# First gather stage of a two-layer graph network: eight of 702 tiles fetched row by row from SP's queue

## The chip, the cores and the metric

The kernel runs on one core of a Trainium2 chip. The metric is the device time of one execution in microseconds (us), lower is better. Engines are called as in the profile: PE (matrix engine), DVE (vector), ACT (scalar), POOL (GpSimd), SP (the queue that issues most of the plain DMAs).

## The reference

N = 6250 nodes of D = 256 features, E = 100000 edges. Layer 0 adds a graph convolution, a linear attention and a mixture of experts; layer 1 has the same three parts in another form. The change touches only the first of them, the sum over the edges' sources:

```
xn = _layernorm(x, axis=-1)
src, dst = (edge_index[0], edge_index[1])
agg = jax.ops.segment_sum(x[src], dst, num_segments=x.shape[0])      # x is xn here
h = agg + x
h1 = h @ W1 + b1
...
qkv = (x @ w_qkv).reshape(B, N, 3, HEADS, hd)                        # the linear attention beside it
```

`dst` is sorted and `src` is random, so each edge needs one row of 1 KB from anywhere in xn.

## The kernel before

Everything is written out by hand: five instruction streams (one for each engine and SP) and semaphores between them. The stage in question is `Phase("g1")`. Before it, xn has been written to HBM as `xn_d`. In the stage, the edges are cut in tiles of 128. The first HT = 80 tiles are counted instead of gathered (lines 1045 to 1065 and 1250 to 1270). The other 702 tiles are gathered: POOL issues one indirect DMA for each (line 883), which puts 128 rows of xn_d in one of 24 slots of `got`. Two tiles make a group; there are 351 groups. PE multiplies both tiles of a group with 0/1 matrices `hot` (line 1282), which adds the rows of one target node, and DVE adds the result to a ring in SBUF (line 1095). POOL may refill a pair of slots once PE has done the group GB = 12 groups back (line 880).

The order of work on each engine comes from `timeline`: a list of steps, and for each kind of work the steps at which it starts and its lag. Tile k is gathered at step k. Group g is summed by PE at step 2g + 11. Beside the groups, on the same steps:

- QKV, 25 blocks of 250 nodes, every 11 steps from step 42: SP loads the block's rows of xn (`load_xn`, line 808, by the helper at line 104, in two pieces of 112 and 13 partitions), DVE scales them (line 1114, 6 steps later), PE uses them (line 1267 at 7 steps, line 1295 at 8), projects (1305, 1314), and SP stores the query features (`store_q`, line 816, 23 steps later, after DVE's line 1125).
- `load_rest` (line 844), once, at step 76: 8 small weight pieces, the edge attributes, the weights of the next parts, three vectors whose elements lie apart in HBM (line 859), and 8 pieces of `w1b` (line 864), all from SP.
- ATT, 50 tiles of the attention's output, every 7 steps from step 333: SP loads `qt`, `xa`, `x0` and stores the result. UPS, 25 blocks of the next projection: SP loads `own` and stores `h`.

SP works strictly in order, so a wait in its stream holds everything behind it. The lines that a reader needs most:

```
GROUPS = every(1, 2, NGL)
QKV = every(HP + 2, 11, NB)
def load_xn(i):
    xrs.wait(e, i - 2, "t1")
    heavy.wait(e, i - 2, "sums")
    xn_in.start_rows(e, xn[:, i % 2, :, :], spread(xn_d[0:N, :])[:, 2 * i:2 * i + 2, :], i % 2)
def store_q(i):
    feat.wait(e, i, "q")
timeline(LAST_STEP, ..., (QKV, [(load_xn, 0), (store_q, 23)]), ..., ([QKV[0] + 34], [(load_rest, 0)]))
```

Of the kernel before, what the change touches and what calls it, by code (L numbers as in the profile page):

```python
# [24 lines left out]
I32 = mybir.dt.int32  # L25
# [4 lines left out]
ds = bass.ds  # L30

N, D, E = 6250, 256, 100000
P = 128
TN = 125
BN = 2 * TN
NB = N // BN
# [5 lines left out]
NG = NTILE // 2  # L42
# [27 lines left out]
HT, HEAVY, PER = 80, 80, 50  # L70
# [69 lines left out]
def gps_kernel(nc, A, out):  # L140
# [41 lines left out]
    def scratch(name, shape, dt=F32):  # L182
        return nc.dram_tensor(name, shape, dt).ap()
# [12 lines left out]
    with top:  # L196
# [23 lines left out]
        gin_bias = layer0.enter_context(nc.sbuf_tensor("gin_bias", [P, HC], F32))  # L220
        hid = layer0.enter_context(nc.sbuf_tensor("gin_hid", [P, 2, HC, BN], F32))
        tables = top.enter_context(ExitStack())
        base_i = tables.enter_context(nc.sbuf_tensor("base_i", [1, NG], I32))
        rel = tables.enter_context(nc.sbuf_tensor("rel_all", [P, NG, 2], F32))
        dstf = tables.enter_context(nc.sbuf_tensor("dst_all", [P, RR * ST], F32))

# [3 lines left out]
        xn_d = scratch("xn_d", (2 * N, D))  # L230
# [20 lines left out]
        with nc.Block() as block:  # L251
            @block.gpsimd
            def _(e):
                e.memset(ident[:, :], 0.0).then_inc(s_const, 1)
                e.iota(iota[:, :], pattern=[[1, P]], base=0, channel_multiplier=0,
                       allow_small_or_imprecise_dtypes=True).then_inc(s_const, 1)
                e.memset(ones[:, :], 1.0).then_inc(s_const, 1)
                e.memset(neg_half[:, :], -0.5).then_inc(s_const, 1)
                e.wait_ge(s_const, 1)
                e.affine_select(out=ident[:, :], in_=ident[:, :], compare_op=ALU.not_equal, fill=1.0, base=0,  # L260
                                pattern=[[-1, P]], channel_multiplier=1).then_inc(s_const, 1)
                e.wait_ge(s_const, 5)
# [218 lines left out]
        with Phase("p3f") as ph:  # L481
# [4 lines left out]
            got = ph.sb("got", [P, D])  # L486
# [90 lines left out]
        def load_chunk(e, emb, n, sem):  # L577

            for at, rows, runs in chunk_rows(n):
                e.dma_start(emb[at:at + rows, 0:runs * K1],  # L580
                            A["edge_attr_10"][(n * P + at) * P:(n * P + at) * P + (rows - 1) * P + runs, :]
                            .rearrange("(r q) f -> r (q f)", q=runs)).then_inc(sem, 16)

        def copies(n):

            return max(1, P // n)

        def one_hot(e, to, offsets, w=WIN):
# [28 lines left out]
        with Phase("g1") as ph:  # L617
            GB, HR, SR, LEAD, AR = 12, 7, 2, 10, 4
            got = ph.sb("got", [P, 2 * GB, D])
# [25 lines left out]
            wqkv = ph.sb("wqkv", [P, DC, 3 * D])  # L645
# [18 lines left out]
            qt = ph.sb("qt", [P, AR, DC, TN])  # L664
# [31 lines left out]
            tallied = ph.steps("tallied", "add")  # L696
            heavy = ph.steps("heavy", "sums")
            joined = ph.steps("joined", "add")
            landed = ph.landing("got", GB, 2)
            ready = ph.steps("ready", "hot")  # L700
            summed = ph.steps("summed", "sums")
            own_in = ph.landing("own", SR, 2)
# [15 lines left out]
            proj = ph.steps("proj", "kv0", "kv1", "q")  # L718
# [33 lines left out]
            NL, NGL = NTILE - HT, NG - HP  # L752
            TILES = range(NL)
            GROUPS = every(1, 2, NGL)
            COUNT = every(0, 1, HP)
            QKV = every(HP + 2, 11, NB)
            MIX = [QKV[-1] + 27]
            ATT = every(MIX[0], 7, NT)
            WTS = every(QKV[-1] + 23, 6, ST)
            UPS = []  # L760
# [7 lines left out]
            LAST_STEP = max(NL + LEAD + 8, UPS[-1] + 22, ATT[-1] + 40, WTS[-1] + 8)  # L768
# [5 lines left out]
            def bank_of(q):  # L774
                return q % 3 if q in AFTER else q % 2
# [7 lines left out]
            def out_at(i):  # L783
                return (7, 0) if i >= ALONE else (3, 250)

            LAST_IN = [max((k for k in range(q) if bank_of(k) == bank_of(q)), default=-1) for q in range(-(-NGL // 2))]

            def sums_at(g):
                return ps[:, bank_of(g // 2), g % 2 * D:(g % 2 + 1) * D]

            with nc.Block() as block:
                @block.sync
                def _(e):
# [71 lines left out]
                    def load_edges(i):  # L865
                        rcopy.wait(e, ST - 1, "T")
                        load_chunk(e, emb, 0, e_in)
                    timeline(LAST_STEP, ([u - 10 for u in UPS], [(load_own, 0)]), ([WTS[-1] + 8], [(load_edges, 0)]),
                             (QKV, [(load_xn, 0), (store_q, 23)]), (ATT, [(store_att, 33), (load_x0, 3), (load_xa, -3), (load_qt, -3)]),
                             (UPS[:-2], [(store_h, 16)]), ([QKV[0] + 34], [(load_rest, 0)]))  # L870
                    e.wait_ge(s_tables, 2 * 16)
                    for u in range(AR):
                        xp_out.wait(e, u, (NT - 1 - u) // AR)
# [3 lines left out]
                @block.gpsimd  # L877
                def _(e):
                    def gather(k):
                        if k % 2 == 0:  # L880
                            summed.wait(e, k // 2 - GB, "sums")
                            e.sem_inc(s_held["Pool"], 1)
                        landed.start(e.indirect_dma_start(got[:, k % (2 * GB), :], None, xn_d[0:N, :],  # L883
                                                          bass.IndirectOffsetOnAxis(ap=idx[:, HT + k:HT + k + 1], axis=0)),
                                     k // 2 % GB)

                    timeline(LAST_STEP, (TILES, [(gather, 0)]))
# [97 lines left out]
                def _(e):  # L985
# [264 lines left out]
                def _(e):  # L1250
# [19 lines left out]

                    def sums(g):
                        w = WINS[g + HP]
                        landed.wait(e, g % GB, g // GB)
                        ready.wait(e, g, "hot")
                        added.wait(e, 2 * LAST_IN[g // 2] + 1, "add")
                        if g // 2 in AFTER and bank_of(g // 2) == 2:
                            scaled.wait(e, 0, "wr")
                        r = copies(w)
                        for c in range(DC):
                            to = sums_at(g)[:, c * r * w:(c + 1) * r * w].rearrange("p (r w) -> p r w", r=r)  # L1280
                            for j in range(2):
                                mm = e.matmul(to, got[:, 2 * (g % GB) + j, c * P:(c + 1) * P],  # L1282
                                              hot[:, g % HR, j, 0:w].unsqueeze(1).broadcast_to([P, r, w]),
                                              start=(j == 0), stop=(j == 1))
                        summed.done(mm, "sums")
# [126 lines left out]
                    def project_up(q):  # L1412
                        def stage(i):
# [4 lines left out]
                            for k in range(2):  # L1418
# [90 lines left out]
        with Phase("p5") as ph:  # L1509
# [44 lines left out]
            row = ph.sb("row", [TN, 1])  # L1554
# [39 lines left out]
            LAST_STEP = due + 1  # L1594
# [347 lines left out]
        with Phase("p6") as ph:  # L1942
# [7 lines left out]
            to = ph.sb("to", [P, YB, 2], I32)  # L1950
# [7 lines left out]
            ids = ph.steps("ids", "goes", "to")  # L1958
# [14 lines left out]
            LAST_STEP = NJ + 12  # L1973
# [210 lines left out]
        with Phase("p8f") as ph:  # L2184
# [4 lines left out]
            got = ph.sb("got", [P, 2, D])  # L2189
# [156 lines left out]
        with Phase("g2") as ph:  # L2346
            GB, HR, LEAD, FIRST = 13, 7, 5, 0
            XI, XB, XR, FR = 5, 4, 8, 4
            ring = ph.sb("ring", [P, SL, RING1 + WIN])
            got = ph.sb("got", [P, 2 * GB, D])  # L2350
# [44 lines left out]
            landed = ph.landing("got", GB, 2)  # L2395
# [10 lines left out]
            summed = ph.steps("summed", "sums")  # L2406
# [7 lines left out]
            proj = ph.steps("proj", "k", "v")  # L2414
# [19 lines left out]
            GROUPS = every(FIRST, 1, NG)  # L2434
# [16 lines left out]
            LAST_STEP = P9[-1] + 26  # L2451
# [420 lines left out]
        with Phase("p11") as ph:  # L2872
# [18 lines left out]
            at = DC + 4 * NE1  # L2891
# [17 lines left out]
            sums = ph.steps("sums", "bias", "z")  # L2909
# [233 lines left out]
```

## Time and profile before

| what | value |
|---|---|
| median of 3 runs | 3398.73 us (3393.67 to 3401.86) |
| the profiled execution's own time | 3394.2 us |
| its span, first to last instruction | 3392.6 us |
| busy share of the span | PE 82%, POOL 53%, DVE 50%, ACT 43% |
| first gather, line 883 on POOL | at 58.7 us |
| last gather | at 1139.1 us |
| last sum over a gathered group, line 1282 on PE | at 1156.1 us |
| mean granted clock of PE | 0.909 |

Spans and times of the trace are counted from the span's start. The stage takes the first third of the kernel. "Idle before" is the time that an engine's datapath stood still before an instruction, and the name after the arrow is what ended it; "issue" stands where the profile shows nothing that was waited for.

### The profile page before, as it was taken

What the parts mean: (1) busy time and instruction counts of PE and PEld (TensorE: products, weight loads), DVE (VectorE), ACT (ScalarE), POOL (GpSimd) and SP (SyncE); (2) the same over time, 40 slices, a digit from 0 to 9 for tenths busy, and PEclk for the clock granted to TensorE, in tenths of its full rate; (3) what the DMA queues carried; (4) which work ended last, traced back from release to release, by engine and by line L of the source; (5) the groups of instructions that cost most, each with busy time, mean ns of one, the idle gap of its engine ahead of it and who ended that gap; (6) DMA issues with size and microseconds to landing.
All of it is one profiled execution on the core that took longest, in us unless ns stands there. A gap on an engine that the chain in (4) does not pass through costs nothing. (4 is left out here: it accounts for less than half of the span.)

```text
span 3392.6 us, 53187 instructions
## 1 busy us (share of the span) xinstructions
PE 2795.0 (82%) x14911; PEld 2337.6 (69%) x14911; DVE 1699.2 (50%) x5384; ACT 1444.9 (43%) x4052; POOL 1790.7 (53%) x1939
## 2 busy tenths in 40 slices
PE   1788888888778799699965888888787787779998
PEld 1677667777767788588863666566566676668887
DVE  5532222576556556735543545555455565553333
ACT  4022221253222255335555757677546664532221
POOL 5566666665666335536656666666666666610000
PEclk9899888999899999899987989898878888889999
DMA  7254344666555377435544343333345554442222
GB/s 217 82 163 119 117 120 121 199 184 187 166 182 179 114 221 233 150 108 165 162 131 140 107 115 107 113 108 112 101 120 161 149 147 129 136 128 73 73 73 63
DMA packets 292630, 464.33 MB, mean 137 GB/s; under 512 B 89497, under 2 KB 224578, under 8 KB 291260
## 3 DMA queue, kind: packets, MB, share of 16 engines
q1 hardware_dynamic: 210710, 238.37, 23.9%
q0 software_dynamic: 81216, 221.98, 22.5%
q8 instruction: 116, 1.90, 0.2%
q14 instruction: 156, 1.28, 0.1%
q10 hardware_dynamic: 432, 0.79, 0.1%
HBM read 349.16 MB, written 111.83 MB: 136 GB/s over the span
## 5 line engine op out<-in xcount | busy, mean ns | idle before, releaser
L2543 POOL DMA_INDIRECT g_got<-xm_d,idx x782 | 760.3, 972 | 461.2 <-issue 206.1
L883 POOL DMA_INDIRECT g_got<-xn_d,idx x702 | 678.4, 966 | 418.7 <-issue 201.5
L2174 PE MATMUL ps<-g_hotw,g_got 128*128 128x128 f32 (+11 forms) x3128 | 473.6, 302 | 182.8 <-DVE g_hot L590 59.2
L2174 PEld LDWEIGHTS ps<-g_hotw,g_got 128*128 128x128 f32 x3128 | 447.2, 213 | 245.6 <-issue 208.9
L1282 PEld LDWEIGHTS ps<-g_hot,g_got 128*128 128x128 f32 x2808 | 382.4, 205 | 110.7 <-issue 105.6
L1282 PE MATMUL ps<-g_hot,g_got 128*128 128x120 f32 (+4 forms) x2808 | 403.6, 289 | 63.1 <-issue 54.6
L2592 ACT ACTIVATE g_hotw<-g_hot,g_wr 128x16 f32<-128x16 f32 (+8 forms) x1308 | 299.5, 309 | 47.7 <-DVE g_hot L590 34.0
L1467 POOL TENSOR_TENSOR p_ln_rs<-p_ln_pre,neg_half 125x2 f32<-125x2 f32 x50 | 35.2, 703 | 474.5 <-DVE p_ln_pre L1462 474.5
L2678 DVE TENSOR_TENSOR g_ring<-g_ring,ps 128x84 f32 (+10 forms) x391 | 132.5, 339 | 181.8 <-remote 90.3
L1421 PE MATMUL ps<-g_hT,g_w 128*128 128x250 f32 x800 | 206.7, 401 | 16.0 <-issue 14.0
L2814 PE MATMUL ps<-g_half 128*125 128x512 f32 x400 | 198.8, 641 | 5.5 <-issue 5.2
L2089 POOL DMA_INDIRECT z_d<-p_yj,p_to x108 | 128.0, 1185 | 140.9 <-DVE p_to L2122 121.6
L2066 PE MATMUL ps<-gin_hid,p_wj 128*128 128x256 f32 x864 | 197.7, 382 | 0.9 <-DVE p_wj L2112 0.8
L1095 DVE TENSOR_TENSOR g_ring<-g_ring,ps 128x40 f32 (+9 forms) x351 | 72.9, 208 | 247.9 <-remote 123.6
L1707 PE MATMUL ps<-gin_w,gin_hid 128*125 128x256 f32 x800 | 188.0, 384 | 9.1 <-POOL p_before L1769 9.1
L3019 ACT ACTIVATE p_hid<-ps,p_b 128x250 f32<-128x250 f32 x200 | 82.8, 466 | 251.7 <-PE ps L2980 251.7
L1421 PEld LDWEIGHTS ps<-g_hT,g_w 128*128 128x128 f32 x800 | 157.7, 205 | 40.2 <-issue 20.1
L2066 PEld LDWEIGHTS ps<-gin_hid,p_wj 128*128 128x128 f32 x864 | 165.3, 192 | 24.3 <-DVE p_wj L2112 1.2
L2980 PE MATMUL ps<-p_f3T,p_w 128*128 128x250 f32 x800 | 175.6, 376 | 3.4 <-DMA p_w<-in_L_ffn_W 3.4
L2998 PE MATMUL ps<-p_w,p_hid 128*125 128x256 f32 x800 | 176.8, 379 | 0.0
L1707 PEld LDWEIGHTS ps<-gin_w,gin_hid 128*125 128x125 f32 x800 | 147.5, 189 | 29.7 <-issue 9.5
L2980 PEld LDWEIGHTS ps<-p_f3T,p_w 128*128 128x128 f32 x800 | 151.8, 190 | 23.2 <-issue 3.4
(385 smaller groups left out, 5079.3 us busy)
## 6 DMA issues: line engine op xcount, KB each, us to landing
h_d<-gin_hid SPq DMA_DIRECT2D x23, 1000.0 KB
gin_hid<-h_d SPq DMA_DIRECT2D x23, 1000.0 KB
job_in<-jobs_d SPq DMA_DIRECT2D x54, 258.0 KB
g_got<-xm_d,idx POOLq DMA_INDIRECT x782
g_got<-xn_d,idx POOLq DMA_INDIRECT x702
p_z<-z_d SPq DMA_DIRECT2D x50, 224.0 KB
q_d<-g_qo SPq DMA_DIRECT2D x25, 250.0 KB
g_xa<-xn_d SPq DMA_DIRECT2D x50, 125.0 KB
```

The lines of the kernel that those rows point to most:

```text
L883: landed.start(e.indirect_dma_start(got[:, k % (2 * GB), :], None, xn_d[0:N, :], bass.IndirectOffsetOnAxis(ap=idx[:, HT + k:HT + k + 1], a ...
L1282: mm = e.matmul(to, got[:, 2 * (g % GB) + j, c * P:(c + 1) * P], hot[:, g % HR, j, 0:w].unsqueeze(1).broadcast_to([P, r, w]), start=(j == ...
L1421: mm = e.matmul(ps[:, 5 + n % 2, k * BN:(k + 1) * BN], w1[:, c, f:f + P], hT[:, i % 2, c, :], start=(c == 0), stop=(c == DC - 1))
L1707: mm = e.matmul(ps[0:TN, i % 2, t * D:(t + 1) * D], hid[:, slot(i), c, t * TN:(t + 1) * TN], w2[:, c, :], start=(c == 0), stop=(c == HC - 1))
L2066: mm = e.matmul(ps[:, 2 * k + u, o * JOB:(o + 1) * JOB], w[:, c, o * P:(o + 1) * P], src[:, u, c, :], start=(c == 0), stop=(c == DC - 1))
L2174: mm = e.matmul(to, rows[j][:, c * P:(c + 1) * P], hotw[:, j, c * w:4 * w].unsqueeze(1).broadcast_to([P, r, n]), start=(j == 0), stop=(j = ...
L2543: landed.start(e.indirect_dma_start(got[:, 2 * (g % GB) + j, :], None, xm_d[0:N, :], bass.IndirectOffsetOnAxis(ap=idx[:, 2 * g + j:2 * g + ...
L2592: ins = e.activation(hotw[:, u, 1, m * w:(m + 1) * w], hot[:, u, 1, 0:w], ACT.Copy, scale=chunk(n)[:, k, m:m + 1])
L2678: added.done(e.tensor_tensor(to, to, sums_of(bank_of(g)[0], w, bank_of(g)[1]), ALU.add), "add")
L2814: mm = e.matmul(ps[0:TN, bank, :], kT[:, i % 2, c, :], wkv[:, c, at:at + INNER], start=(c == 0), stop=(c == DC - 1))
L2980: mm = e.matmul(ps[:, q, m * BN:(m + 1) * BN], w1[:, k, c, f * P:(f + 1) * P], f3T[:, u, :, c * TN:(c + 1) * TN], start=(c == 0), stop=(c ...
L2998: mm = e.matmul(ps[0:TN, 4 + u, t * D:(t + 1) * D], hid[:, u, k, f, t * TN:(t + 1) * TN], w2[:, k, f, :], start=(j == 0), stop=(j == 2 * F ...
```

## The change

Eight tiles are no longer gathered by POOL: the second tile of groups 33, 65, 97, 129, 209, 251, 293 and 335. SP fetches their 128 rows one at a time, each by a DMA of 1 KB whose HBM address comes from a register. Sixteen row numbers at a time are loaded into registers from a piece of `src` in SBUF (partition 32 of the tensor that held `base_i`). The first four tiles go to columns of `qt`, which the attention uses later; the other four go to the projection weights `wqkv` after their last use. The rows are spread over SP's steps: tiles 0 to 3 two rows a step from steps 4, 68, 132 and 196; tiles 4 to 7 three rows in two steps from steps 333, 417, 501 and 585. PE waits for the rows by two semaphores more (`far0`, `far1`), 10 steps or more after the last row's step.

```diff
             landed = ph.landing("got", GB)
+            s_ids, s_far = ph.sem("ids"), [ph.sem(f"far{u}") for u in range(2)]
...
+            READ = 16
+            FETCH = [[4 + 64 * n + p // 2 for p in range(P)] for n in range(4)]
+            FETCH += [[QKV[-1] + 28 + 84 * n + 2 * (p // 3) - (p % 3 == 0) for p in range(P)] for n in range(4)]
+            SIDE = [-(-(at[-1] + 10 - LEAD - 1) // 2) for at in FETCH]
...
+                    def fetch(n):
+                        def stage(p):
+                            if p == 0:
+                                e.wait_ge(s_ids, 16 * (n + 1))
+                                if n == OLD:
+                                    proj.wait(e, NB - 1, "q")
+                                elif 3 <= n < OLD:
+                                    summed.wait(e, SIDE[n - 3], "sums")
+                            if p % READ == 0:
+                                e.reg_load(numbers, ids[0:1, n % 3 * P + p:n % 3 * P + p + READ])
+                            row = e.snap(numbers[p % READ], min_val=0, max_val=N - 1)
+                            e.dma_start(apart(n)[p:p + 1, :], xn_d[ds(row, 1), :]).then_inc(s_far[n % 2], 16)
+                        return stage
...
-                             (UPS[:-2], [(store_h, 16)]), ([QKV[0] + 34], [(load_rest, 0)]))
+                             (UPS[:-2], [(store_h, 16)]), ([QKV[0] + 34], [(load_rest, 0)]),
+                             (every(0, 1, LAST_STEP), [(fetches, 0)]))
...
                         if k % 2 == 0:
                             summed.wait(e, k // 2 - GB, "sums")
                             e.sem_inc(s_held["Pool"], 1)
+                        if k % 2 and k // 2 in SIDE:
+                            return
...
-                        landed.wait(e, g % GB, g // GB)
+                        e.wait_ge(landed.sems[g % GB], 16 * arrivals[g])
+                        if g in SIDE:
+                            n = SIDE.index(g)
+                            e.wait_ge(s_far[n % 2], 16 * P * (n // 2 + 1))
```

In the built program POOL's row of gathers goes from 702 to 694. SP's stream in the stage gets 1024 row DMAs, each with one instruction of register arithmetic ahead of it (ISA), 64 loads of row numbers (TENSOR_LOAD) and 8 loads of `src`. The first place is SP's stream from the end of `load_rest` to `load_xn` of block 4. Before:

```order
L861 DMA g_w2r<-in_L_gnn_fc_w 128x64
L864 DMA g_w1b<-in_L_gnn_fc_w 10x64 x8
L104 DMA g_xn<-xn_d 112x512
L104 DMA g_xn<-xn_d 13x512
L816 DMA q_d<-g_qo 128x500
L104 DMA g_xn<-xn_d 112x512
L104 DMA g_xn<-xn_d 13x512
```

Now (lines of the changed file; the last rows before `load_xn`):

```order
L905 DMA g_qt<-xn_d 1x256
L903 TENSOR_LOAD base_i
L904 ISA
L905 DMA g_qt<-xn_d 1x256
L904 ISA
L905 DMA g_qt<-xn_d 1x256
L904 ISA
L905 DMA g_qt<-xn_d 1x256
L904 ISA
L905 DMA g_qt<-xn_d 1x256
L104 DMA g_xn<-xn_d 112x512
L104 DMA g_xn<-xn_d 13x512
```

Between the last piece of `w1b` and `load_xn` of block 4 there now stand 20 row DMAs with their arithmetic and 2 TENSOR_LOADs; the same 22 rows a block stand between each two later `load_xn` until step 259.

The second place is PE's stream at the first of the eight groups, number 33. Before:

```order
L1282 MATMUL ps<-g_hot,g_got 128x120 x3
L1327 MATMUL ps<-g_v,g_k 128x160 [waits g1_accd,g1_acts,g1_feat]
L1327 MATMUL ps<-g_v,g_k 128x160 x3
L1282 MATMUL ps<-g_hot,g_got 128x120 [waits g1_added,g1_ready,g1_got9]
L1282 MATMUL ps<-g_hot,g_got 128x120 x3
```

Now:

```order
L1379 MATMUL ps<-g_v,g_k 128x160 [waits g1_accd,g1_acts,g1_feat]
L1379 MATMUL ps<-g_v,g_k 128x160 x3
L1334 MATMUL ps<-g_hot,g_got 128x120 [waits g1_ready,g1_added,g1_far0,g1_got9]
L1334 MATMUL ps<-g_hot,g_qt 128x120
L1334 MATMUL ps<-g_hot,g_got 128x120
L1334 MATMUL ps<-g_hot,g_qt 128x120
```

The matmuls stay in number and place; the group waits for one semaphore more.

## Rows read from the trace of the kernel before

**Rows 1.** The page's costliest groups: xcount | busy, mean ns of one | idle before, releaser
```profile
L883 POOL DMA_INDIRECT g_got<-xn_d,idx x702 | 678.4, 966 | 418.7 <-issue 201.5
L1282 PE MATMUL ps<-g_hot,g_got 128*128 128x120 f32 (+4 forms) x2808 | 403.6, 289 | 63.1 <-issue 54.6
```
**Rows 2.** Windows of the stage: PE, PEld, DVE, ACT, POOL busy, PE clock, DMA share, GB/s
```profile
150.00:565.00 415.00, 355.71 (x1969) 286.00 (x1969) 109.10 (x435) 83.84 (x220) 267.21 (x277) 0.90 0.44 127
565.00:1140.00 575.00, 473.18 (x2785) 416.88 (x2783) 339.69 (x964) 173.36 (x421) 354.24 (x369) 0.92 0.59 180
```
**Rows 3.** Tile g_got from 94 to 1157 us: what ended the idle time
```profile
  issue: 338.9, 854
  PE ps L1282: 109.5, 61
  remote: 107.6, 52
  DVE g_hot L590: 7.1, 1
  ACT g_rq L916: 0.3, 1
```
**Rows 4.** Timelines of POOL and PE: start, us, engine line op [idle before]
```profile
97.42 0.95 POOL L883 DMA_INDIRECT g_got<-xn_d,idx  x1 [8.39 <-PE ps L1282]
...
1139.15 0.95 POOL L883 DMA_INDIRECT g_got<-xn_d,idx  x1 [0.30 <-issue]
...
1155.37 1.02 PE L1282 MATMUL ps<-g_hot,g_got 128*128 128x88 f32 x8
```
**Rows 5.** Waits of SP's queue from 58 to 1140 us: total, times, longest
```profile
SPq L816 <- DVE g_qo L1125: 329.2, 22, 20.1
```
**Rows 6.** Timeline of SP around load_rest
```profile
188.29 5.33 SPq L847 DMA_DIRECT2D g_parts<-in_L_gnn_w  x8
...
214.13 3.16 SPq L864 DMA_DIRECT2D g_w1b<-in_L_gnn_fc_w  x8
217.97 0.09 SPq L104 DMA_DIRECT2D g_xn<-xn_d  x2
...
218.56 0.84 SPq L104 DMA_DIRECT2D g_xn<-xn_d  x2
```
**Rows 7.** Timelines of PE and DVE at blocks 4 and 5
```profile
220.29 1.12 PE L1267 MATMUL ps<-gin_hid,g_xn 125*128 125x80 f32 x8 [1.90 <-DMA g_xn<-xn_d]
...
233.98 1.01 PE L1267 MATMUL ps<-gin_hid,g_xn 125*128 125x80 f32 x8
...
220.27 0.61 DVE L1114 TENSOR_SCALAR g_xr<-g_xn,ratio 125x256 f32<-125x256 f32 x2 [1.81 <-DMA g_xn<-xn_d]
...
228.71 0.81 DVE L1114 TENSOR_SCALAR g_xr<-g_xn,ratio 125x256 f32<-125x256 f32 x2
```
**Rows 8.** Timeline of SP: single rows of 1 KB (L2948), and pieces of one partition (L351)
```profile
3036.43 1.17 SPq L2948 DMA_DIRECT2D p_b<-in_L_ffn_b  x1
3037.69 0.51 SPq L2946 DMA_DIRECT2D p_w<-in_L_ffn_W  x1
3038.39 0.26 SPq L2948 DMA_DIRECT2D p_b<-in_L_ffn_b  x1
...
4.31 0.56 SPq L351 DMA_DIRECT2D p_raw_i<-in_src  x2
```
**Rows 9.** SP around its value load at the stage's start; DVE's L1114, first start
```profile
59.77 0.36 SPq L801 DMA_DIRECT2D g_wn<-in_L_mix_w_norm  x1
61.02 1.59 SPq L104 DMA_DIRECT2D g_xn<-xn_d  x4
...
L1114 DVE TENSOR_SCALAR g_xr<-g_xn,ratio x50: 333/348/553, 147.8 to 546.2; 125x256 f32<-125x256 f32 x50
```
**Rows 10.** Windows, columns as in rows 2: around two pauses of PE
```profile
150.00:165.00 15.00, 5.69 (x21) 4.29 (x21) 3.39 (x8) 0.59 (x1) 9.00 (x11) 0.61 0.34 103
...
220.00:235.00 15.00, 14.71 (x86) 12.61 (x87) 7.72 (x33) 2.49 (x8) 10.20 (x11) 0.89 0.49 142
```

More of the change, by code:

```diff
@@ L222, in gps_kernel @@
         tables = top.enter_context(ExitStack())
-        base_i = tables.enter_context(nc.sbuf_tensor("base_i", [1, NG], I32))
+        base_t = tables.enter_context(nc.sbuf_tensor("base_i", [33, NG], I32))
+        base_i, ids = base_t[0:1, :], base_t[32:33, :]
         rel = tables.enter_context(nc.sbuf_tensor("rel_all", [P, NG, 2], F32))
@@ L698, in gps_kernel @@
             joined = ph.steps("joined", "add")
-            landed = ph.landing("got", GB, 2)
+            landed = ph.landing("got", GB)
+            s_ids, s_far = ph.sem("ids"), [ph.sem(f"far{u}") for u in range(2)]
             ready = ph.steps("ready", "hot")
@@ L784, in out_at, with apart, tile_rows @@
                 return (7, 0) if i >= ALONE else (3, 250)
+            READ = 16
+            FETCH = [[4 + 64 * n + p // 2 for p in range(P)] for n in range(4)]
+            FETCH += [[QKV[-1] + 28 + 84 * n + 2 * (p // 3) - (p % 3 == 0) for p in range(P)] for n in range(4)]
+            SIDE = [-(-(at[-1] + 10 - LEAD - 1) // 2) for at in FETCH]
+            assert SIDE[-1] < NGL
+            arrivals = [sum(1 if k in SIDE else 2 for k in range(g % GB, g + 1, GB)) for g in range(NGL)]
+            OLD = next(n for n in range(len(SIDE)) if FETCH[n][0] > QKV[-1] + 24)
+            assert GROUPS[SIDE[OLD - 1]] + LEAD < ATT[0] - 4
+            spots = qt[:, :, :, :].rearrange("p u c n -> p (u c n)")
+            spots1 = wqkv[:, :, :].rearrange("p c n -> p (c n)")
+            def apart(n):
+                return spots[:, n % 3 * D:(n % 3 + 1) * D] if n < OLD else spots1[:, n % 6 * D:(n % 6 + 1) * D]
+            def tile_rows(g):
+                return [apart(SIDE.index(g)) if j and g in SIDE else got[:, 2 * (g % GB) + j, :] for j in range(2)]
             LAST_IN = [max((k for k in range(q) if bank_of(k) == bank_of(q)), default=-1) for q in range(-(-NGL // 2))]
@@ L867, in load_edges, with load_ids, fetches @@
                         load_chunk(e, emb, 0, e_in)
-                    timeline(LAST_STEP, ([u - 10 for u in UPS], [(load_own, 0)]), ([WTS[-1] + 8], [(load_edges, 0)]),
+                    def load_ids(n):
+                        at = (HT + 2 * SIDE[n] + 1) * P
+                        e.dma_start(ids[:, n % 3 * P:(n % 3 + 1) * P], A["src"][at:at + P].rearrange("(a n) -> a n", a=1)).then_inc(s_ids, 16)
+                    numbers = [e.alloc_register(f"g1_row{k}") for k in range(READ)]
+                    def fetch(n):
[11 more added lines that the diff above has]
+                        return stage
+                    def fetches(s):
+                        for n, at in enumerate(FETCH):
+                            for p in range(P):
+                                if at[p] == s:
+                                    fetch(n)(p)
+                    timeline(LAST_STEP, ([max(0, at[0] - 40) for at in FETCH], [(load_ids, 0)]),
+                             ([u - 10 for u in UPS], [(load_own, 0)]), ([WTS[-1] + 8], [(load_edges, 0)]),
                              (QKV, [(load_xn, 0), (store_q, 23)]), (ATT, [(store_att, 33), (load_x0, 3), (load_xa, -3), (load_qt, -3)]),
-                             (UPS[:-2], [(store_h, 16)]), ([QKV[0] + 34], [(load_rest, 0)]))
+                             (UPS[:-2], [(store_h, 16)]), ([QKV[0] + 34], [(load_rest, 0)]),
+                             (every(0, 1, LAST_STEP), [(fetches, 0)]))
                     e.wait_ge(s_tables, 2 * 16)
@@ L1281, in sums @@
                             for j in range(2):
-                                mm = e.matmul(to, got[:, 2 * (g % GB) + j, c * P:(c + 1) * P],
+                                mm = e.matmul(to, tile_rows(g)[j][:, c * P:(c + 1) * P],
                                               hot[:, g % HR, j, 0:w].unsqueeze(1).broadcast_to([P, r, w]),
```

## The prediction

> **What bounds the kernel now.** I read the page's costliest groups first. POOL's 702 gathers are busy 678 us in the kernel's first third, PE's sums over them 404 us [rows 1]. That looks like a stage held by POOL: the gathers start 1.25 us apart where nothing holds them (0.95 of work, 0.30 between [rows 4]), 702 x 1.25 = 878 us of a stage of some 1100. Then I read who waits for whom. In the windows of the stage PE is busy 86% and 82%, POOL 64% and 62% [rows 2]. For the tile `got`, POOL stood still 109.5 us in 61 pieces until PE had freed a pair of slots, and 107.6 us more in 52 pieces at the same place, where the release is written down as "remote" [rows 3]. No row there says that PE waited for a gather: its idle time is "issue", and 7.1 us for DVE. Last, the ends. The last gather is issued at 1139 us, and PE works on the last group, whose data that gather completes, at 1155 [rows 4]; the first wait on the slots, at 97.42 after 8.39 us, shows that POOL had filled all 24 by then. So POOL runs about 24 tiles ahead all through, and PE's in-order stream, with what DVE and ACT hand it, sets the end of the stage.
>
> SP is mostly idle: in 22 of the 25 blocks it waits 329 us in all, 15.0 us a block, for DVE's query features [rows 5]. But there is one place where SP is already the last: `load_rest` holds it from 188.29 to 217.29 (214.13 + 3.16) [rows 6], `load_xn` of block 4 goes out behind it at 217.97, and both DVE (1.81 us) and PE (1.90 us) stand waiting for those rows until 220.3 [rows 7]. This one transfer has no slack, and that decides my forecast.
>
> **The change, part by part.**
>
> POOL loses 8 gathers, 8 x 1.25 = 10 us of its issue. POOL waits 217 us for PE in the stage [rows 3], so these become 10 us more of waiting: 0. If it did count, it would be -10.
>
> The work on PE stays; eight groups wait for one semaphore more, below 0.1 us each: 0, at most 1.
>
> One row on SP. The same form stands twice in the last stage, a row of 1 KB from an address in a register. The second instance: the DMA before it ends at 37.69 + 0.51 = 38.20 (3038.20), it starts at 38.39 and takes 0.26, so 0.45 us with its register arithmetic. The first took 1.17 behind a larger transfer [rows 8]. Below, a one-partition piece without arithmetic is 0.28 (0.56 for 2); above, the eight pieces of weights are 5.33 / 8 = 0.67 each [rows 6]. I take 0.45, the row of the same kind that nothing held up. A load of row numbers: the value load at the stage's start stands between 60.13 and 61.02, 0.89 us with its arithmetic and range check [rows 9]; these have no check. I take 0.6, between 0.35 and 0.89.
>
> The start. 76 rows and 5 loads now stand ahead of `load_xn` of block 0: 76 x 0.45 + 5 x 0.6 = 37 us, plus some 2 us for the first piece of `src`, so it goes out near 101 instead of 61.02 [rows 9]. DVE takes block 0 at 147.8 [rows 9], more than 40 us after. Cost 0. At 1 us a row it would still be in time.
>
> Block 4. Ahead of `load_rest`, the 22 rows of a block, some 11 us, fit in the 15.0 that SP waits. Behind it come 20 rows and 2 loads: 20 x 0.45 + 2 x 0.6 = 10.2 us. The transfer's own two pieces take 0.85 in place of 0.09 (as the next ones do [rows 6]), but the 0.68 us that SP stood before it goes. So it lands 10.3 us later, and PE and DVE stand still 10.3 us longer. With the bounds, 20 x 0.28 + 0.7 = 6.3 to 20 x 0.67 + 1.8 = 15.2. **+10.3.** Nothing covers it: PE's stream is in order and sets the end.
>
> Block 5. 22 rows, one load, the store and the transfer make 0.9 + 0.4 + 9.0 + 0.6 + 0.85 = 11.8 us from one to the next, so it lands at about 242.4. DVE wants it at 228.71 + 10.3 = 239.0, 3.4 us earlier; PE at 233.98 + 10.3 = 244.3 [rows 7]. DVE is late, PE's own wait isn't; DVE's sums come late but two banks lie between them and PE. 0.5, between 0 and 3.4.
>
> Later blocks. A block costs SP 22 x 0.45 + 0.8 = 10.7 us more against 15.0 us in which it waited [rows 5]. It gains 4 us on PE a block, so no later one is late. The limit is (15.0 - 0.8) / 22 = 0.65 us a row.
>
> Attention. Four tiles cost 4 x (128 x 0.45 + 8 x 0.6) = 250 us of SP over 575. Its own DMAs there, about 275 at some 0.45 [rows 6, 8], take 124. Together 65%: 0. Each load is issued 10 steps or more (about 16 us) ahead of its use, and the rows put at most some 8 us between.
>
> PE's clock. From 150 to 165 us PE paused for 7 us and its granted clock was 0.61; from 220 to 235, with 1.9 us of pause, 0.89 [rows 10]. 0.61 means that most of that stretch ran at 1.2 GHz and not 2.4, part of it after work came back. The longer pause at 220 should bring some of this: 1.0, between 0 and 3.
>
> Sum: 10.3 + 0.5 + 1.0 = **+11.8 us**. The profiled execution took 3394.2 us, so 3406.0 for its like; the median of the three runs, 3398.73, lies 4.5 us higher, and against that I forecast **3410.5 us**, 0.35% slower. A measurement of this kernel can tell about 0.2%, 6.8 us, from no change.
>
> **The rivals.**
>
> POOL is the bound after all (the other side). Then 8 gathers less let PE's data come earlier at eight places, -10 us, and block 4's delay hides under PE's wait for gathers: 3389. It would decide if PE ever waited for `got`. Against it: 217 us of POOL waiting for PE, no wait the other way [rows 3], 16 us between the last gather and its use [rows 4]. 5%. The Trainium skill has a rule for this change (Perfetto Trace Analysis, DMA Optimizations): where descriptor generation is the bottleneck, share DMAs among the engines that can issue them. And it has one that speaks against it (DMA: Bandwidth & Descriptors, Issuing engines are not separate DMA queues): another issuing engine saves only the issuing time. By the first the sum would be -10, by the second no more than that; the rows here show a POOL that waits for PE, so neither applies as a gain.
>
> Block 4's stall is given back. While PE stands, DVE and ACT finish what PE would next have waited for, and the half-speed stretch that follows at 221 in any case falls into the pause. If half comes back: 10.3 / 2 = +5, 3404, within 0.2%. For it: PE is busy only 86% from 150 to 565 [rows 2]. Against it: the rest of the gaps is short and from its own chain, which shifts with it. 22%.
>
> A row costs more than 0.65 us on SP, with gathers on the same DMA engines. Then SP, not PE, sets the pace of the 17 blocks from block 4 to step 259. At 0.67 us: block 4 +15, block 5 up to 8, and 22 x 0.02 a block: +25 to 30, 3425. At 1.17 [rows 8] it is 22 x 0.5 a block over some 17 blocks on top, near +200 and more, and PE would wait at the eight groups too. Against it: the two-piece loads among the gathers take 0.84, 0.42 each [rows 6], as they do alone at the start. 10%, of which 2% for the far end.
>
> **How the numbers follow.** Forecast (+7 to +17, 3405.5 to 3416) 63%, half given back 22%, rows dearer 10%, POOL the bound 5%. The range goes from 3400 (the lower part of the given-back case) to 3427 (rows at 0.67) and leaves out POOL's case, the far end of the dear rows and a little of each: 3400 to 3427. Slower by over 0.2%: the forecast, the dear rows: 0.73. Within 0.2%: the given-back case, less a point: 0.21. Faster: 0.06.
>
> **What would show it.** SP's timeline: `load_xn` of block 4 issued near 228 instead of 217.97, and PE's line 1267 and DVE's 1114 at block 4 with 11 to 12 us of idle time ended by DMA g_xn, near 230.6. The rows 0.45 us apart. From there all of PE's stream later by 11 to 12 us, the last sum at about 1168. POOL: 694 gathers, its waits for PE longer by 10 us, no wait of PE for `far0`, `far1` or `got`. I am wrong if PE's idle time at block 4 is under 6 us, if later blocks wait for g_xn as well, or if the sum of PE's waits falls.

## The result and the profile after

The changed kernel takes 3462.72 us (median of 8 runs, 3449.21 to 3475.75); the kernel before, run beside it, 3397.92 (8 runs, 3390.97 to 3401.86). The ratio is 1.0191, 95% interval 1.0171 to 1.0211: 65 us slower, between 58 and 72. The profiled execution took 3470.9 us, 76.7 more than that of before, so differences read from the two traces come out some 12 us larger than the difference of the medians.

The costliest groups of the page, with columns as in [rows 1]:

```profile
L932 POOL DMA_INDIRECT g_got<-xn_d,idx x694 | 668.1, 963 | 501.0 <-PE ps L1334 213.2
L1334 PE MATMUL ps<-g_hot,g_got 128*128 128x120 f32 (+4 forms) x2776 | 395.5, 292 | 29.6 <-issue 13.8
```

POOL works 10 us less and stands idle 82 us more (501.0 against 418.7). Where the stage's time went is in the list of waits from 94 to 1235 us (total, times, longest):

```profile
POOL g_got L932 <- PE ps L1334: 213.2, 90, 18.9
...
DVE g_xr L1163 <- DMA g_xn<-xn_d: 155.0, 17, 25.6
...
PE ps L1316 <- DMA g_xn<-xn_d: 77.4, 13, 23.1
...
DVE g_hh L1220 <- DMA xp_d<-g_hh: 52.9, 13, 9.3
...
PE ps L1403 <- DMA g_qt<-q_d: 20.4, 9, 5.4
```

Before, DVE and PE waited for a block's rows of xn once, 1.81 and 1.90 us [rows 7]. Now DVE waits 17 times and PE 13 times, and in the attention's phase they wait for `store_att` and `load_qt` too: all of these DMAs are SP's. SP itself, which waited for DVE's query features 22 times for 329.2 us [rows 5], now does so 6 times:

```profile
SPq L835 <- DVE g_qo L1174: 85.9, 6, 19.7
```

So SP has become the engine that the others wait for. DVE's scaling of the blocks tells how much of it happens by the last block (first and last start; before 147.8 to 546.2 [rows 9]):

```profile
L1163 DVE TENSOR_SCALAR g_xr<-g_xn,ratio x50: 333/350/558, 149.8 to 591.5; 125x256 f32<-125x256 f32 x50
```

The last block is 45.3 us late, and the last sum of the stage, at 1231.87 instead of 1155.37 [rows 4], 76.5. In these two traces about 45 us are lost in the blocks' phase, 31 in the attention's, nothing behind it.

SP's timeline shows the mechanism. A row of it is a run of like DMAs, with its start and its length:

```profile
68.24 49.20 SPq L905 DMA_DIRECT2D g_qt<-xn_d  x48
117.45 0.70 SPq L890 DMA_DIRECT2D base_i<-in_src  x1
119.14 17.32 SPq L905 DMA_DIRECT2D g_qt<-xn_d  x28
136.98 0.29 SPq L104 DMA_DIRECT2D g_xn<-xn_d  x2
...
154.01 20.50 SPq L905 DMA_DIRECT2D g_qt<-xn_d  x22
...
177.11 19.03 SPq L905 DMA_DIRECT2D g_qt<-xn_d  x20
...
198.32 6.00 SPq L866 DMA_DIRECT2D g_parts<-in_L_gnn_w  x8
...
223.74 2.96 SPq L883 DMA_DIRECT2D g_w1b<-in_L_gnn_fc_w  x8
228.17 10.21 SPq L905 DMA_DIRECT2D g_qt<-xn_d  x20
238.48 0.76 SPq L104 DMA_DIRECT2D g_xn<-xn_d  x2
...
255.49 16.77 SPq L905 DMA_DIRECT2D g_qt<-xn_d  x20
...
276.74 11.70 SPq L905 DMA_DIRECT2D g_qt<-xn_d  x20
```

The 20 rows behind `load_rest` took 10.21 us with one load of row numbers among them; the other stands ahead of them (two loads of 1.23 us, columns as in [rows 9]):

```profile
L903 SPq TENSOR_LOAD <-base_i x2: 1227/1232/1236, 226.7 to 235.5; - x2
```

Both loads and the rows together take 11.6 us, from 226.74 to 238.38, against the 10.2 of the prediction. But the rows of other blocks took 20.50 (22 rows), 19.03, 16.77 and 11.70 (20 rows): with their loads 0.93, 0.95, 0.84 and 0.59 us a row. The blocks' phase has 15 runs of 20 rows: 10.2 to 21.1 us, 14.9 in the mean, so 0.51 to 1.05 us a row and 0.75 in the mean. With 19 to 20 us a block ahead of it, SP reached `load_rest` at 198.32 instead of 188.29 [rows 6], 10 us late. `load_xn` of block 4 went out at 238.48, 20.5 us later than before, half of it from the rows behind `load_rest`, half from those ahead. What PE and DVE then did (columns as in [rows 7]):

```profile
241.62 1.99 PE L1316 MATMUL ps<-gin_hid,g_xn 125*128 125x80 f32 x8 [23.13 <-DMA g_xn<-xn_d]
```

```profile
241.60 0.62 DVE L1163 TENSOR_SCALAR g_xr<-g_xn,ratio 125x256 f32<-125x256 f32 x2 [25.65 <-DMA g_xn<-xn_d]
```

PE's pause grew from 1.90 to 23.13 us, 21.2 and not 10.3. What the loads of row numbers took, and the DMA instructions alone (duration in ns, min/median/max):

```profile
L903 SPq TENSOR_LOAD <-base_i x64: 7/1226/2344, 66.9 to 1180.0; - x64
```

```profile
L905 SPq DMA_DIRECT2D g_qt<-xn_d x512: 2/228/1408, 68.2 to 524.3; - x171
```

A row's DMA instruction is 0.23 us at the median and up to 1.41. From the start of one row's DMA to the start of the next it is 0.73 us at the median; where nothing holds SP up, as behind `load_rest`, it is 0.42. So more is lost between the DMAs than in them. That has to be explained: what makes SP stand still within a run of rows?

### The profile page after: what moved, and what is told of

It reads as the page before. It is cut to its first block and busy times, and to the rows that moved or that the text cites. A ratio compares the mean times of both kernels' runs of the same rounds, so it can differ in the third digit from the quotient of the medians.

```text
span 3469.3 us, 56330 instructions
## 1 busy us (share of the span) xinstructions
PE 2792.5 (80%) x14911; PEld 2344.4 (68%) x14911; DVE 1698.8 (49%) x5384; ACT 1446.9 (42%) x4052; POOL 1784.7 (51%) x1931
## 3 DMA queue, kind: packets, MB, share of 16 engines
q1 hardware_dynamic: 212774, 239.43, 23.3%
q0 software_dynamic: 80832, 220.94, 22.2%
## 5 line engine op out<-in xcount | busy, mean ns | idle before, releaser
L932 POOL DMA_INDIRECT g_got<-xn_d,idx x694 | 668.1, 963 | 501.0 <-PE ps L1334 213.2
L2226 PE MATMUL ps<-g_hotw,g_got 128*128 128x128 f32 (+11 forms) x3128 | 486.0, 304 | 219.1 <-issue 130.9
L2226 PEld LDWEIGHTS ps<-g_hotw,g_got 128*128 128x128 f32 x3128 | 454.5, 214 | 287.8 <-issue 287.0
L1334 PE MATMUL ps<-g_hot,g_got 128*128 128x120 f32 (+4 forms) x2776 | 395.5, 292 | 29.6 <-issue 13.8
L3050 PEld LDWEIGHTS ps<-p_w,p_hid 128*125 128x125 f32 x800 | 149.9, 187 | 22.7 <-issue 0.3
```

Of the source, the lines that this page charges most:

```text
L1334: mm = e.matmul(to, tile_rows(g)[j][:, c * P:(c + 1) * P], hot[:, g % HR, j, 0:w].unsqueeze(1).broadcast_to([P, r, w]), start=(j == 0), st ...
L2226: mm = e.matmul(to, rows[j][:, c * P:(c + 1) * P], hotw[:, j, c * w:4 * w].unsqueeze(1).broadcast_to([P, r, n]), start=(j == 0), stop=(j = ...
L3050: mm = e.matmul(ps[0:TN, 4 + u, t * D:(t + 1) * D], hid[:, u, k, f, t * TN:(t + 1) * TN], w2[:, k, f, :], start=(j == 0), stop=(j == 2 * F ...
```

## The experiments

The kernel before ran beside each group of them. Its median was 3397 us in the first group and 3421 to 3431 in the others, so each experiment is read by its ratio to the kernel before of its own group. The trace of the kernel before is of the first group. Of the later groups only e16 has nearly the same kernel (one load moved, ratio 0.9995), and its last sum is at 1173.5 us, 18 later than in the trace of before: where late times of later groups are compared, they are compared with that.

### Which phase, and what POOL's share is

**e1_first_four**: tiles 4 to 7 go back to POOL.

```diff
-            FETCH += [[QKV[-1] + 28 + 84 * n + 2 * (p // 3) - (p % 3 == 0) for p in range(P)] for n in range(4)]
```

> Only tiles 0 to 3 (the blocks' phase) are fetched row by row; the other four go back to POOL. Theory A (each phase pays for its own rows: SP, at 0.73 us a row, cannot keep the blocks' pace, and again cannot keep the attention's): +40 to +50 us against the kernel before, no slip after the last block. Theory B (the rows of the blocks' phase do all of it; the attention's slip of some 28 us is a late effect of the shifted streams): +60 to +75. The prediction's own theory (one transfer at block 4): +10 to +12.

Ratio 1.0122 (1.0100 to 1.0145), +41 us; the last sum at 1200.37, 45.0 later than before.

**e2_last_four**: tiles 0 to 3 go back to POOL.

```diff
-            FETCH = [[4 + 64 * n + p // 2 for p in range(P)] for n in range(4)]
```

> Only tiles 4 to 7 (the attention's phase) are fetched row by row. Theory A: +20 to +30 us, with DVE and PE waiting for DMA xp_d and g_qt as in the changed kernel. Theory B: within 5 us of the kernel before. The prediction's own theory: 0.

1.0067 (1.0051 to 1.0083), +23 us; the last sum at 1177.52, 22.2 later. The two halves add up (41 + 23 = 64, measured together 65), and each kernel has the waits of its own phase: theory A. The prediction's 0 for the attention's phase is refuted.

**e3_gathers_out**: the eight gathers are left out, and SP fetches no rows.

```diff
-                             (every(0, 1, LAST_STEP), [(fetches, 0)]))
...
-                return [apart(SIDE.index(g)) if j and g in SIDE else got[:, 2 * (g % GB) + j, :] for j in range(2)]
+                return [got[:, 2 * (g % GB) + (0 if g in SIDE else j), :] for j in range(2)]
```

> POOL's eight gathers are left out and SP fetches nothing, so eight tiles' sums use the rows of the group's other tile (work left out). If POOL has no part in the pace, as the prediction has it: 0, within 5 us. If its gathers counted: -10 us.

0.9966 (0.9953 to 0.9979), -11.5 us. I had expected nothing. A gather less is worth 1.4 us, though no row says that PE waits for one. Nor does PE wait for the transfers: in the trace of before each gather is 32 packets of 4096 B on queue 0, the last of them 2.3 to 8.9 us behind the gather's start, and every group's first matmul starts at least 13 us after the last packet of its second gather (at least 16 us in the change).

**e4_rows_beside**: all 702 gathers on POOL, and SP's rows beside them, unused.

```diff
-                        if k % 2 and k // 2 in SIDE:
-                            return
```

> All 702 gathers stay on POOL and PE sums them; SP fetches the eight tiles' 1024 rows as in the change, PE waits for them but doesn't use them. If all the loss is SP's rows: the same time as the changed kernel, +65 within 5 us. If the removed gathers had given something back, up to 10 us more than it.

1.0223 (1.0202 to 1.0243), +76 us. So the change's +65 is +76 of rows and -11 of gathers, which fits e3.

**e11_40_out**: 40 gathers left out (the second tile of groups 30, 38, ...), no rows.

> 40 gathers left out, the second tile of every eighth group from group 30 on, no rows on SP (40 tiles' sums use the group's other tile; work left out). If a gather is worth its time on POOL: 40 x 1.25 = -50 us. If the -11.5 us of eight gathers is what else that kernel changed or chance: -12 or less. If POOL's part is real but runs out: between them.

0.9853 (0.9832 to 0.9874), the medians 49 us apart: 1.2 us a gather. The price comes out near POOL's whole step of 1.25 us, for 40 as for 8. It doesn't hold for all of them, as e10 below shows, and why it is so near to POOL's step is open.

### What makes SP's rows dear

**e5_fixed_rows**: the same number of row DMAs, with constant addresses.

```diff
-                            if p % READ == 0:
-                                e.reg_load(numbers, ids[0:1, n % 3 * P + p:n % 3 * P + p + READ])
-                            row = e.snap(numbers[p % READ], min_val=0, max_val=N - 1)
-                            e.dma_start(apart(n)[p:p + 1, :], xn_d[ds(row, 1), :]).then_inc(s_far[n % 2], 16)
+                            row = (1237 * n + 449 * p) % N
+                            e.dma_start(apart(n)[p:p + 1, :], xn_d[row:row + 1, :]).then_inc(s_far[n % 2], 16)
```

> The change with the 1024 row numbers written into the DMAs: no loads of row numbers, no register arithmetic, other rows than the graph's (the eight tiles' sums are of fixed rows). SP issues about 1090 instructions less, the same number of DMAs. Theory P (the pauses fall on each of SP's instructions, so half the instructions make half of them, and the 64 loads cost 1.1 us each): a row costs some 0.35 to 0.45 us, and the loss falls from 65 to 25 us or less. Theory D (each one-row DMA is what is slowed, at about 0.65 us whatever its address): the loss stays at 45 us or more.

1.0032 (1.0016 to 1.0048), +11 us. Theory P; it doesn't tell the loads' part from the arithmetic's. DVE now waits for xn once, at block 4:

```profile
DVE g_xr L1161 <- DMA g_xn<-xn_d: 7.6, 1, 7.6
```

and SP's 20 rows behind `load_rest` take 5.9 us, 0.29 a row (7.3 us in the mean of the 15 runs of 20, 0.37 a row):

```profile
219.22 5.87 SPq L903 DMA_DIRECT2D g_qt<-xn_d  x20
225.18 0.75 SPq L104 DMA_DIRECT2D g_xn<-xn_d  x2
```

This kernel does what the prediction had described: one transfer 7.2 us late (225.18 against 217.97 [rows 6]), one stall, and no later block late. Its last sum, at 1184.0, is 10.5 us behind that of e16.

**e7_few_gathers** and **e10_few_no_rows**: POOL issues the first 24 gathers only; the second without SP's rows.

```diff
-                        if k % 2 and k // 2 in SIDE:
+                        if k // 2 >= GB:
                             return
```

> The change, but POOL issues only the first 24 gathers (PE sums old rows from then on; work left out). Theory T (SP's pauses come from the gathers: their issue on POOL or their transfers): the rows run at 0.43 us nearly throughout, a mean of 0.50 or less, the loads near 0.9 us, and DVE waits for g_xn at block 4 only, by some 12 us. Theory R (the rows themselves, or SP alone): mean row 0.7 us as before, and DVE's waits for g_xn stay near 150 us.

> As the run before, and SP fetches no rows (work left out): the kernel before with 24 gathers instead of 702. If the gathers cost PE nothing (the prediction: POOL waits for PE): within 5 us of the kernel before. If each gather costs the stage something, as the eight left out suggest (11.5 us, 1.4 us each): the stage is shorter by far more, 50 us and up, until PE's own work bounds it.

3184.92 and 3157.81 us, ratios 0.930 and 0.922. The kernel e7 has both conditions in one trace: its 24 gathers start between 58.8 and 88.0 us, and then POOL is still. SP, from 68.5 to 98 and from 98 to 112 us (a run that crosses a window's end is cut there):

```profile
68.87 29.32 SPq L905 DMA_DIRECT2D g_qt<-xn_d  x18
```

```profile
97.97 13.90 SPq L905 DMA_DIRECT2D g_qt<-xn_d  x30
```

18 rows in 29.3 us, most of it beside POOL's gathers back to back, then 30 rows in 13.9 us, 0.46 with their loads. Later runs of 20 rows in this kernel take 9.4 to 11.1 us, nearly all under 10, where the change has 10.2 to 21.1. And the loads take 1.147 us at least, 1.230 at the median:

```profile
L903 SPq TENSOR_LOAD <-base_i x64: 1147/1230/2226, 66.0 to 886.8; - x64
```

Theory T, with one miss: DVE still waits 83.5 us for xn, in 17 pieces, since the whole stage runs faster. Between these two kernels the rows still cost 27 us (3184.92 against 3157.81), with PE's wait for xn at block 4 17.3 us against 6.4: rows at the cheap price aren't free either. The other half of the finding stands in e10. The kernel before with 24 gathers is 267 us faster, where the prediction had POOL wait for PE at no cost. Its group of sums, against 403.6, 289 and 63.1 in [rows 1], and the first window of [rows 2]:

```profile
L1329 PE MATMUL ps<-g_hot,g_got 128*128 128x120 f32 (+4 forms) x2808 | 358.8, 275 | 0.3 <-DVE g_hot L591 0.2
```

```profile
150.00:565.00 415.00, 405.02 (x2610) 345.32 (x2609) 178.40 (x643) 125.37 (x312) 0.00 (x0) 0.99 0.24 71
```

PE's idle time of 63.1 us ahead of the sums, 54.6 of it put down to "issue", is gone, and the granted clock is 0.99 in place of 0.90, between its two levels of 1.2 and 2.4 GHz nearly always at the upper one. A sum's matmul is 275 ns at the median in both traces; its mean falls from 289 to 275 because fewer run at the lower clock. With the gathers, PE pauses between instructions while it waits for nothing. Of the 63.1 us, 49.3 stand ahead of the second to the eighth matmul of a group, which wait for no semaphore. One group in the trace of before runs in one piece, and a later one in four:

```profile
345.30 1.05 PE L1282 MATMUL ps<-g_hot,g_got 128*128 128x120 f32 x8
...
347.47 0.27 PE L1282 MATMUL ps<-g_hot,g_got 128*128 128x120 f32 x1
347.93 0.49 PE L1282 MATMUL ps<-g_hot,g_got 128*128 128x120 f32 x3 [0.19 <-issue]
348.65 0.26 PE L1282 MATMUL ps<-g_hot,g_got 128*128 128x120 f32 x1 [0.23 <-issue]
349.36 0.49 PE L1282 MATMUL ps<-g_hot,g_got 128*128 128x120 f32 x3 [0.44 <-issue]
```

The pauses have a grain. The last three pieces start 0.72 and 0.71 us apart. In the whole stage, 117 times one piece of PE's work behind a pause follows another within 3 us; in 53 of them the starts are 0.69 to 0.74 us apart, in 28 more 1.40 to 1.46. SP's rows in the change show the same: within 0.03 us, 29% of them start 0.42 us after the one before, 12% start 0.72 after, 9% 1.43 and 3% 2.15; in e7 66% start 0.42 after, 5% 0.72 and next to none 1.43 or 2.15. No run shows what sets this step.

Over the whole of the sums, before and in e10 (columns as in [rows 2]):

```profile
94.00:1157.00 1063.00, 896.27 (x5171) 764.20 (x5171) 500.63 (x1571) 262.16 (x652) 655.16 (x678) 0.91 0.51 153
```

```profile
94.00:906.00 812.00, 792.45 (x5177) 699.16 (x5178) 498.54 (x1578) 266.54 (x652) 0.00 (x0) 1.00 0.29 90
```

Of the 251 us between them, 147 are idle time of PE (167 against 20) and 104 its busy time for the same matmuls, at a clock of 1.00 in place of 0.91. PE is then busy 98% of the stage, so its own work is the bound, and 678 gathers give 0.39 us each where the first 8 or 40 gave 1.2 to 1.4. At which number between 40 and 678 the gain ends, no run shows.

**e12_half_bytes**, **e13_half_rows** and **e18_16_rows**: the change, with smaller gathers from number 25 on: 128 half rows, 64 rows, 16 rows.

```diff
-                        landed.start(e.indirect_dma_start(got[:, k % (2 * GB), :], None, xn_d[0:N, :],
+                        landed.start(e.indirect_dma_start(got[:P if k < 2 * GB else P // 2, k % (2 * GB), :], None, xn_d[0:N, :],
```

> The change, with POOL's gathers from number 25 on fetching half rows, 128 pieces of 512 B each instead of 1 KB (wrong numbers in the sums, same work on PE). The same instructions on POOL and the same count of pieces, half the bytes. Theory B (the bytes in flight make the pauses): SP's mean row falls from 0.73 toward 0.58 or less, PE's idle 'issue' time halves, and the stage is 60 us or more shorter. Theory N (the count of pieces or POOL's issue makes them): no change beyond 10 us.

> The change, with POOL's gathers from number 25 on fetching 64 of the 128 rows, 1 KB each (half the edges' rows are stale; same work on PE). Half the bytes and half the pieces, the same count of gather instructions. If the pieces count: the stage 60 us or more shorter and the mean row near 0.58 us, where half the bytes alone did little. If only the number of POOL's gather instructions counts: no change in this one either. If the bytes count: the same as with half rows.

> The change, with POOL's gathers from number 25 on fetching 16 rows in place of 128 (most rows of the sums are stale). 64 rows changed nothing in SP's row cost. If the gather instruction has a fixed part that holds the others up: SP's mean row stays at 0.7 us or more and the stage within 15 us of the change's 1137. If it goes with the rows, but only below some count: mean row under 0.6 us, the stage 60 us or more shorter.

Ratios 1.0202 (1.0179 to 1.0224), 1.0219 (1.0197 to 1.0240) and 1.0278 (1.0247 to 1.0309): +69, +75 and +95 us against the +65 of the change. Smaller gathers bring nothing back; with 16 rows it is even slower, and its stage (1163.6 us against 1137.1, from different groups) lies outside both theories; I have no reason for it. POOL's instruction hardly shrinks either: 963 ns for the whole gather, 918 and 866 for 64 and 16 rows.

```profile
L932 POOL DMA_INDIRECT g_got<-xn_d,idx x694 | 601.3, 866 | 613.1 <-PE ps L1334 287.3
```

So the bytes in flight don't do it, and hardly the count of rows.

**e15_memsets**: the gathers from number 25 on replaced by a memset and a small power on POOL.

```diff
+                        if k // 2 >= GB:
+                            e.memset(got[:, k % (2 * GB), 2:D], 1.0).then_inc(s_fill, 1)
+                            e.tensor_tensor(got[:, k % (2 * GB), 0:2], ones[:, 0:2], neg_half[:, 0:2], ALU.pow).then_inc(s_fill, 1)
+                            return
```

> The change, with POOL's gathers from number 25 on replaced by a memset of the slot and a two-element power (0.7 us elsewhere in this kernel), about 1 us of POOL's work for each (the sums are of constants; work left out). If it is the gather as a DMA that holds up SP's and PE's instructions: rows at a median and mean near 0.42 and 0.46 us, PE's idle 'issue' gone, the stage below 960 us, as with 24 gathers. If any busy POOL does it: mean row near 0.73 us and a stage as in the change, some 1130 us.

3191.25 us, ratio 0.930, as with 24 gathers. POOL is busy, 742 and 316 ns for each slot; SP's rows and PE don't mind:

```profile
L935 POOL TENSOR_TENSOR g_got<-ones,neg_half 128x2 f32<-128x2 f32 x670 | 497.0, 742 | 0.1
```

```profile
150.00:565.00 415.00, 394.28 (x2549) 336.78 (x2548) 169.24 (x615) 116.50 (x295) 328.56 (x684) 0.98 0.23 71
```

```profile
217.44 9.81 SPq L906 DMA_DIRECT2D g_qt<-xn_d  x20
```

It is the gather as a DMA, whatever its size, that holds up the other engines' instructions.

### Whether an earlier load or fewer rows save it

**e8_xn_ahead**: the change, with `load_xn` 13 steps earlier.

```diff
-                             (QKV, [(load_xn, 0), (store_q, 23)])
+                             (QKV, [(load_xn, -13), (store_q, 23)])
```

> The change, with the blocks' rows of xn loaded 13 steps (some 20 us) earlier in SP's stream. If the loss were the one late transfer at block 4, as predicted: all of it goes, within 5 us of the kernel before. If SP sets the pace of the blocks (17.5 us of work a block against 15 of room), 13 steps ahead hide some 20 us of its lag and no more: the loss falls from 65 to 40 to 50 us, and SP's row costs stay at a mean of 0.73 us.

1.0229 (1.0211 to 1.0246), +78 us. The one-transfer theory is refuted, and so is my estimate that 20 us could be hidden. `load_rest` and all rows ahead of it still stand in front of a block's load, now block 5's, for which DVE waits 23.3 us.

**e16_before_xn**: the same edit on the kernel before, as a control.

> The kernel before, with the blocks' rows of xn loaded 13 steps earlier, nothing else. If the earlier load is harmless: -2 to 0 us (it takes away block 4's wait of 1.9 us). If it is what made the version with four slow tiles 12 us slower and the one with eight 78 us: +8 to +15.

0.9995 (0.9979 to 1.0011): harmless, and no gain either.

**e14_four_slow** and **e17_four_slow_back**: four tiles at half the rate, with the earlier load and without it.

```diff
+            FETCH = [[4 + 128 * n + p for p in range(P)] for n in range(2)]
+            FETCH += [[QKV[-1] + 28 + 168 * n + 4 * p // 3 for p in range(P)] for n in range(2)]
```

> A milder version: four tiles instead of eight, one row a step in the blocks' phase (3 rows in 4 steps in the attention's), and xn loaded 13 steps earlier. SP then has 11 rows a block, 8 + 1 us of work against 15 of room, so it keeps up. If a tile taken from POOL is worth its 1.3 us and rows that SP has time for cost nothing: -5 us, faster than the kernel before. If the row DMAs and loads slow the other engines by themselves, as POOL's gathers do: 0 to +10.

> The four slow tiles with xn loaded where it was. 10 rows and a load, some 8.5 us, then stand between load_rest and block 4's load. If the 12 us of the version with the earlier load came from the rows' instructions: +12 and some 8 us for block 4, near +20. If they came from the earlier load: +8 at most.

1.0036 (1.0021 to 1.0051), +12 us, and 1.0046 (1.0028 to 1.0063), +16 us. The waits for a DMA in the stage of e14 are down to one:

```profile
DVE g_xr L1163 <- DMA g_xn<-xn_d: 0.8, 1, 0.8
```

Without the earlier load PE waits 15.3 us at block 4. The two ratios differ by some 4 us, from two groups, and either is good to about 5; so of a stall of 15.3 us at least a part is given back, and by the two ratios most of it. But the version in which nobody waits for SP is still slower than the kernel before.

**e19_four_fixed** and **e20_four_out**: e14 with constant addresses (the edit of e5), and e14 without any rows (the edit of e3).

> The four slow tiles with the earlier load of xn, and fixed row numbers written into the DMAs (the four tiles' sums are of other rows). If the 12 us came from the loads and the register arithmetic among the rows: within 4 us of the version without rows, -5 to 0 against the kernel before. If the row DMAs themselves cost the others time: +8 to +12 as with registers.

> The same four gathers left out and no rows on SP, with the earlier load of xn (four tiles' sums use the group's other tile; work left out). A gather was worth 1.2 to 1.4 us (8 left out: -11.5; 40: -49): -5 us. If four are worth nothing measurable here: 0.

1.0012 (0.9996 to 1.0027), +4 us, and 0.9986 (0.9972 to 1.0001), -5 us. The four gathers give 5 back; the 512 row DMAs take 9; the loads and the arithmetic among them some 8 more. The last two steps are as wide as their intervals, but their order is the same as with eight tiles. That these 17 us, with no wait for SP, are the other engines' instructions held up by SP's, as POOL's gathers hold them up, is argued from this and not shown. No version here beats the kernel before.

## Why the prediction was wrong

It forecast 3410.5 us, +11.8, and the range ended at 3427; the sign was right, the size wrong by 52 us. Two steps failed: the price of a row on SP among gathers, with all that rested on SP keeping up, and the zero for POOL's gathers. Step by step:

- **POOL's 8 gathers less, 0**: failed. They are worth 11.5 us (e3, and e4 against the change), near the price of 10 that the rival "POOL is the bound" had given, and not by its mechanism: PE never waits for a gather's data, before or after. When a group's sums begin, POOL is 16 to 24 tiles ahead until the last few groups, and its last gather is issued 16 us ahead of its use. But each gather costs PE some of its own instructions' time, and this stood in the profile of before as idle time put down to "issue": 54.6 us ahead of the sums [rows 1]. I had read "issue" as belonging to PE's own chain.
- **A row on SP at 0.45 us**: right only where POOL is still (0.46 with loads in e7) and in a few stretches among gathers, as behind `load_rest`. Among gathers the same row took 0.51 to 1.05 us with its loads, 0.75 in the mean. I had chosen the row of the same form, from the last stage [rows 8], and POOL issues no gathers there; the one other reading of the form, 1.17, stands in the same stage and is no price among gathers either. **This is the term that was mis-sized.** The load of row numbers, taken at 0.6, is 1.23; that term too was too small.
- **Block 0, cost 0**: right. `load_xn` went out at 136.98, not near 101, and DVE took the block at 149.8, 2.0 later than before.
- **Block 4, +10.3**: rows and loads behind `load_rest` took 11.6 where 10.2 was worked out, but PE's pause grew by 21.2. What failed is "the 22 rows of a block, some 11 us, fit in the 15.0 that SP waits": at 19 to 20 us a block they don't, and `load_rest` began 10 us late.
- **No later block late**: failed with the same number. The limit that I had worked out, 0.65 us a row, was the right test; with the loads put into the row it is 15.0 / 22 = 0.68, and the mean row of the blocks' phase, 0.75, is above it. SP set the pace to the last block, 45.3 us late.
- **Attention, 0**: failed. e2 gives +23. A busy share of 65%, worked out with the cheap row, hid that DVE and PE wait there for SP's stores and loads, 52.9 and 20.4 us.
- **PE's clock, +1.0**: the stage's granted clock fell, 0.88 against 0.90 from 150 to 565 us. It wasn't measured by itself.
- The rival **"a row costs more than 0.65 us"**, at 10%, is what happened; its mechanism, its place and its limit fit the trace. The range ended at its near end, 0.67.

The Trainium skill's rule (DMA: Bandwidth & Descriptors, Issuing engines are not separate DMA queues), that a second issuing engine saves only the issuing time, agrees in size: a tile taken from POOL saved 1.4 us, near its issue of 1.25, and cost 76 / 8 = 9.5 us on SP.

## What to carry to other kernels

Take an instruction's price from a stretch in which the same neighbours are at work: the same row cost 0.46 us beside a still POOL and 0.75 in the mean beside gathers. If a price has a point at which an engine becomes the bound, as 0.65 us did here, give the rows on the dear side of it their full weight, and count the work ahead of the critical transfer, not only behind it. Idle time of PE that is put down to "issue" can be another engine's doing, so that fewer instructions there pay although nobody waits for it.

## What the runs showed of the hardware

POOL's indirect DMAs hold up the instructions of SP and PE. With 702 of them PE stands idle 63.1 us ahead of its sums at a clock of 0.91; with 24, 0.3 us at 1.00, and the kernel is 267 us faster. The same time of POOL's on memsets and powers does not do it (3191 us, as with 24 gathers). Half the bytes, half the rows or an eighth of them in each gather brought nothing back (+69, +75 and +95 us against +65). The pauses come in steps of some 0.71 us, on PE and on SP. What in the making of such a DMA holds the others up, no run here shows.

The Trainium skill (SBUF — State Buffer, SBUF: two separate sides) says that a DMA and a compute engine cannot slow each other in SBUF, since their ports are separate. No run here speaks against it: fewer bytes or rows in flight brought nothing back. So it is not from bytes shared in SBUF that each of 8 or 40 gathers costs 1.2 to 1.4 us beside the matmuls.

A load of 16 registers from SBUF on SP takes 1.23 us at the median, 1.15 at the least in e7, where POOL is still for nearly all of them.
